# One tile's load cut into seven loads over every fourth partition

**Trace summary.** The page is one execution under the profiler, slowest core; times in us unless marked ns, Lnnn a source line. Parts: engine busy times, 40 slices in busy tenths (PEclk is TensorE's granted clock), DMA queues, the critical chain, the costliest instruction groups (busy, mean ns, idle before and its releaser), DMA issues.

```text
span 110.1 us, 1925 instructions
## 1 busy us (share of the span) xinstructions
PE 49.6 (45%) x868; PEld 31.3 (28%) x868; DVE 95.5 (87%) x67; ACT 13.8 (13%) x18; POOL 7.2 (7%) x12
## 2 busy tenths in 40 slices
PE   0087000000199991000079991000079995977770
PEld 0085000000055650000034550000035544966640
DVE  0269999999999967999999989999999999999941
ACT  4259993000000000000000000000000001000100
POOL 8900000000000000000000000000000002011110
PEclk9999999999999999855556999655558999999999
DMA  3999999999999999999999999999999999999500
GB/s 71 403 424 431 420 417 424 428 428 428 424 428 420 420 411 424 431 428 424 428 420 420 415 428 428 424 428 424 417 407 411 413 408 404 399 392 386 174 1 7
DMA packets 7464, 42.17 MB, mean 383 GB/s; under 512 B 896, under 2 KB 2432, under 8 KB 4256
## 3 DMA queue, kind: packets, MB, share of 16 engines
q1 hardware_dynamic: 7376, 41.95, 92.7%
q10 hardware_dynamic: 80, 0.10, 0.4%
HBM read 42.04 MB, written 0.00 MB: 382 GB/s over the span
## 4 chain that ended last, share of the span: by engine, by line
DMA 47%; SPq 28%; PE 11%; DVE 10%; issue 2%
DMA raw<-bfts 47%; SPq L200 16%; SPq L204 12%; PE acc L349 10%; DVE raw L292 9%; PE p_x L367 0%; PE p_x L374 0%; DVE mixed L308 0%; PE p_y L381 0%; DVE y_out L316 0%; DVE x L312 0%; DVE x L314 0%
## 5 line engine op out<-in xcount | busy, mean ns | idle before, releaser
L292 DVE STREAM_TRANSPOSE raw<-raw 128x2560 f32<-128x2560 f32 (+6 forms) x54 | 91.1, 1734 | 5.3 <-DMA raw<-bfts 3.3
L349 PE MATMUL acc<-raw,w_diag 128*32 128x256 f32 (+1 forms) x800 | 43.5, 374 | 50.7 <-DVE raw L292 50.7
L349 PEld LDWEIGHTS acc<-raw,w_diag 128*32 128x32 f32 x800 | 26.0, 120 | 67.6 <-DVE raw L292 33.0
L247 ACT COPY w_diag<-w_cols 32x640 f32<-32x640 f32 x8 | 10.4, 1349 | 1.3 <-DVE w_cols L270 1.2
L250 ACT COPY w_sums<-acc 128x256 f32<-128x256 f32 x1 | 0.4, 372 | 73.5 <-PE acc L349 73.5
L221 POOL TENSOR_TENSOR mixed<-w_sums,mix 128x256 f32<-128x256 f32 x1 | 0.7, 725 | 85.9 <-ACT w_sums L250 85.9
L265 DVE COPY to_all<-small 32x128 f32<-32x128 f32 x1 | 0.9, 851 | 4.8 <-DMA small<-params 4.8
L217 POOL MEMSET w_diag<- 128x5120 f32 x1 | 4.4, 4354 | 0.0
L323 PE MATMUL p_cols<-small,to_all 32*128 32x38 f32 x2 | 0.6, 402 | 5.8 <-DVE to_all L265 5.8
L323 PEld LDWEIGHTS p_cols<-small,to_all 32*128 32x128 f32 x2 | 0.5, 308 | 5.8 <-DMA small<-params 5.8
L336 PE MATMUL acc<-part_row,ftb_all 1*128 1x256 f32 x4 | 2.0, 664 | 0.0
(11 more groups left out here) (43 smaller groups left out, 13.1 us busy)
## 6 DMA issues: line engine op xcount, KB each, us to landing
raw<-wfts SPq DMA_DIRECT2D x16, 1280.0 KB, 20.0
raw<-bfts SPq DMA_DIRECT2D x9, 1280.0 KB, 33.2
raw<-bfts SPq DMA_DIRECT2D x6, 640.0 KB, 19.7
raw<-bfts SPq DMA_DIRECT2D x4, 480.0 KB, 21.7
raw<-bfts SPq DMA_DIRECT2D x4, 320.0 KB, 15.1
raw<-bfts SPq DMA_DIRECT2D x4, 240.0 KB, 12.4
raw<-bfts SPq DMA_DIRECT2D x4, 160.0 KB, 9.1
raw<-bfts SPq DMA_DIRECT2D x4, 80.0 KB, 7.3
```

Of the source, the lines that this page charges most:

```text
L247: nc.scalar.copy(diag[:, :, :, s], w_cols[:].rearrange("p b o c -> p c b o")).then_inc(w_ready, 1)
L292: return nc.vector.transpose(part, part)
L349: done = nc.tensor.matmul(acc[side][j * Q:(j + 1) * Q, tile * Q:(tile + tiles) * Q], w_diag[:, half * HALF_B + b].rearrange("p q s o -> p ...
```

**Timings so far.**

| what | before |
|---|---|
| time, median of 3 runs | 112.1 us (111.94 to 113.2) |
| time of the profiled execution | 111.91 us |
| its span | 110.1 us |
| VectorE busy | 95.5 us (87%) |
| TensorE matmul busy | 49.6 us (45%) |
| DMA, mean over the span | 383 GB/s, 42.17 MB |
| share of the 16 DMA engines taken by the load queue | 92.7% |
| chain that ended last | DMA 47%, SyncE's queue 28%, PE 11%, VectorE 10% |

**Computes.**

```python
w = jnp.einsum('bf,of->bo', wfts, ft_w) + ft_b      # (1024, 5120) x (4, 5120)
b = jnp.einsum('bf,of->bo', bfts, ft_w) + ft_b
acc = stm * jnp.concatenate([w, b], axis=1) + (1.0 - stm) * jnp.concatenate([b, w], axis=1)
l1_x = jnp.clip(acc, 0.0, 1.0)
l2_x = jnp.clip(jnp.einsum('bi,oi->bo', l1_x, l1_w) + l1_b, 0.0, 1.0)
return jnp.einsum('bi,oi->bo', l2_x, l2_w) + l2_b
```

**Patch.** The first of the 27 pieces, a tile of 128 partitions by 2560 features (10,240 bytes a partition), is loaded by seven loads: three that take partitions 0, 4, 8, ...; 1, 5, 9, ...; and 2, 6, 10, ... (32 partitions each), and four of eight partitions four apart (3, 7, ..., 31; 35, ..., 63; and so on). VectorE waits for all seven. All other loads stay.

```diff
+LOW_PIECE, STEP, LOW = 0, 4, 8
+LOW_LOADS = STEP - 1 + P // STEP // LOW
...
             for i, (first, blocks, tile) in enumerate(PIECES):
-                sp.dma_start(raw[1][:, tile, first * Q:(first + blocks) * Q],
-                             feats[1][:, tile, HALF_F + first * Q:HALF_F + (first + blocks) * Q]
-                             ).then_inc(tail_loaded[i], 16)
+                to = raw[1][:, tile, first * Q:(first + blocks) * Q]
+                part = feats[1][:, tile, HALF_F + first * Q:HALF_F + (first + blocks) * Q]
+                if i == LOW_PIECE:
+                    for c in range(STEP - 1):
+                        sp.dma_start(to[c::STEP], part[c::STEP]).then_inc(tail_loaded[i], 16)
+                    for p in range(STEP - 1, P, STEP * LOW):
+                        sp.dma_start(to[p:p + STEP * LOW - STEP + 1:STEP],
+                                     part[p:p + STEP * LOW - STEP + 1:STEP]).then_inc(tail_loaded[i], 16)
+                else:
+                    sp.dma_start(to, part).then_inc(tail_loaded[i], 16)
...
-                dve.wait_ge(tail_loaded[i], 16)
+                dve.wait_ge(tail_loaded[i], 16 * LOW_LOADS if i == LOW_PIECE else 16)
                 turn(1, *piece).then_inc(tail_turned, 1)
```

**Outcome.** Run time went up by 1.2%.

The changed kernel takes 113.88 us in the median of 22 executions (112.8 to 140.4); the kernel before, on the same chips, 112.25 us (111.92 to 113.2). The ratio is 1.0124, 95% interval 1.0101 to 1.0146: slower by 1.2%, or 1.4 us. Run again beside the kernel before, the changed kernel had a median of 113.56 us against 112.12 us, and a ratio of 1.0064 (1.0016 to 1.0113); a ratio leaves out executions that lie over 1.5% above the fastest of their kernel, and here that took away three of ten, 114.34 to 114.48 us. The profiled execution of the changed kernel is one of its shorter ones: 113.06 us, with a span of 111.3 us against 110.1 us.

What follows compares the result with a forecast made beforehand. The prediction took the changed tile's landing plus VectorE's gapless work after it as the bound. Between -0.2 us (saved wait) and +0.8 us (later landing) it took +0.2 us, forecasting 112.3 us, range 111.6 to 113.0.

Steps and rivals of the forecast that it cites:

- The end is the landing of the changed tile plus VectorE's own work: Last unit: VectorE waits 0.19 us for its first load, then works 23.37 us without a gap; about 3 us follow.
- The tile lands up to 0.77 us later, all of it on the path, unless that half ran ahead before.: Changed tile's landing: if narrow loads use one half of the engines, up to 0.77 us is added to the time.
- The 0.77 us: Changed tile: one half of the engines carries ten rows of 10 KB, the other six; a row takes 0.39 us.
- The way in which it might have become faster: Last unit: lagging half gets fewer rows, pieces land in time, transposes near 2.85 us; about 110.9 us; over 1% faster: 0.08.
- the six extra issues cost nothing: Load issues of the changed tile: seven of about 0.43 us stand ahead of 70 us, twelve microseconds before the need.

**Why the prediction was wrong.**

The forecast was 112.3 us, with a range up to 113.0 us; measured were 113.88 us. The sign was right, the sum far too small: 0.2 us was taken for a loss of 1.4 to 1.6 us.

The main cause: the four loads of eight partitions run on eight of the 16 DMA engines alone and put these eight about 1.5 us back (next load done at 83.61 us in the mean instead of 82.09). This takes the lead that they had over the two slowest engines, and VectorE, which has hardly any reserve of landed loads, then waits when an engine without a lead is held up. The kernel before with nothing added but a delay of that size, 1.56 us of other loads on eight engines (0.33 MB), took 113.75 us against 112.26 us, ratio 1.0108 (1.0074 to 1.0143), and its trace has the changed kernel's wait before the same piece (0.29 us against 0.27 us). With the tile in four even loads of 32 partitions the time was that of before, 1.0012 (0.9969 to 1.0054). So that the delay of eight engines makes the loss is shown by times; that it does so through later hold-ups, which follow instruction fetches, is argued from where the waits and the late engines stand in the traces.

- "The end is the landing of the changed tile plus VectorE's own work", since VectorE then works 23.37 us without a gap. This step failed. No gap doesn't mean reserve. In the trace of before, a load's slowest completion comes only 0.02 us ahead of its transpose's start at the 1st, the 7th and the 11th piece, and at most 1.2 us anywhere. The chain of waits said as much: it ran over a load until 96.62 us and then over transposes from 96.65 us. The last loads being done well before VectorE only says that the last pieces are small. The landings of the 7th and the 11th piece were as much on the path as that of the first.
- "The tile lands up to 0.77 us later, all of it on the path, unless that half ran ahead before." The condition held: the fourteen other engines, and so at least six of the eight, had been ahead of the two slowest ones by 1.2 to 1.8 us, the tile landed in its usual rhythm (3.13 us after the one before it, 3.09 before), and the price came due 16 us later at another load. The sum looked for the cost at the tile itself and took 0.2 us for it.
- The 0.77 us, two more rows at 0.39 us, was mis-sized. The eight engines went back about 1.5 us. The rest is a collision: two of the four loads of eight partitions write above partition 64, by my reading where the other eight engines are writing, and packets of 10,240 bytes took up to 768 ns instead of 389. With only the two loads above partition 64 the window from 80 to 82 us ran at 274 GB/s, with only the two below at 410 GB/s, the row counts being the same.
- The way in which it might have become faster, that fewer rows let the late half of the engines catch up, didn't come about. The other half carried 6 rows instead of 8, but lost about as much to the collision: the two late engines completed the next load at 83.82 and 83.83 us, 83.63 and 83.68 before. Work was taken from the engines, but not, by this reading, from the place that is written to. The price of this way, 110.9 us, doesn't come out of its rows either: eight tiles at 2.85 us are 22.8 us instead of 23.37, which with the saved wait of 0.19 us gives 111.3 us.
- That the six extra issues cost nothing held: four even loads, with three extra issues, were no slower, and in the changed kernel all issues of the tile are over by 71.7 us, six microseconds before the first DMA engine is done with a part of it (78.11 us).

Not settled is how a delay of 1.5 us becomes 1.4 us of time. In the two traces of the changed kernel VectorE ends 0.58 and 0.67 us later, 0.14 and 0.23 us of it ahead of the changed tile; with the tile in four even loads, which cost nothing in the median, it ended 0.42 us later in the trace as well. Half of the delay (0.78 us of other loads on eight engines) cost 1.0054 (1.0011 to 1.0097), while its trace shows almost no wait. So the untraced executions lose more than the traced ones. A longer wait of the same kind or a lower granted clock of TensorE at the end, which one trace of the variant with only the two loads above partition 64 had (1.83 us of waiting instead of 0.72), would both do; neither was shown for the changed kernel.

The mean granted clock of each execution is on record and speaks against the clock as the main part. Of 31 executions of the kernel before, 20 had 0.85 or more and a median of 112.15 us, the other eleven 0.837 to 0.843 and 113.02 us. The changed kernel had 0.85 or more in 14 of its first 22 executions (the one of 140.4 us aside), with a median of 113.77 us, so it is 1.6 us longer at that clock too. In its second series, though, four of the five executions at 0.85 or more took 112.64 to 112.86 us, so the size of the loss is not the same in each series.

**What to carry to other kernels.**

When loads are split by hand to shift work between DMA engines, check two things: how many engines a narrow load uses, by counting its completions, and whether the partitions that it writes are being written by the other engines at that time. If they are, both can slow down, as here, and nothing is shifted. And where a consumer works without a gap, compare its starts with the landings before calling it the limit: only the distance between them is reserve, and engines that finish early may be what keeps it.

**What the runs showed of the hardware.**

- While loads of eight partitions wrote above partition 64 beside other loads, packets took up to twice as long (up to 768 ns instead of 389 for 10,240 bytes); with such loads below 64 alone no packet did. The DMA share stayed at 1.00 and only GB/s fell, from 410 to 259. A busy share doesn't show such a collision.
- With a full queue the 16 engines don't stay level. After an instruction fetch of 16,384 bytes one engine was 1.2 us behind and kept that distance for over 40 us, and every load then landed with the slowest of them. In all eight traces one engine was late after the first such fetch and two after the second.
- A stride over every fourth partition cost no rate: with the tile in four such loads of 32 partitions, the window from 80 to 82 us ran at 407 GB/s, with the whole tile in one load at 410.
